# A macaron block on eight cores: output projection and second FFN moved out of the recurrence into the next slab's preparation and inverse stages

## The edit

Wo, the third layer norm and the second FFN of slab s no longer stand in chain s and s+1, but in the preparation and inverse stages of slab s+1, in the order of `BEHIND` (W output projection, N norm, T transpose, F second FFN; a and b are halves); the last four tiles trail in and behind the last chain. S, R and I become one stage P, in which queries are scaled first, VectorE alone inverts all diagonal blocks jointly, and keys are scaled in two parts. An addition in the inverse moves from VectorE to a matmul with the identity, and the norm's scaling from GpSimd to ScalarE. In PSUM, M has one set of four banks instead of two sets, and the convolution in the chain has four banks instead of two. The ring has eight slots instead of six, and the eight tiles of Wo are loaded once per slab's group of tiles (the last eight tiles share one load).

```diff
 EPS_LN = 1e-5
-RING = 6
+RING = 8
 NRA, NRE = 8, 4
...
 
-ORDER = [("B", 0)] + [(_st, _s) for _s in range(NSLAB) for _st in "MSRID"]
+ORDER = [("B", 0)] + [(_st, _s) for _s in range(NSLAB) for _st in "MPD"]
...
+BEHIND = "W0a W0b N0 W1a W1b T0 N1 W2a W2b F0a F0b T1 N2 W3a W3b N3 F1a F1b T2 F2a F2b T3 F3a F3b".split()
+LAST = NTT - 4
+
+
+def behind(sl, first, end):
+
+
+    steps = BEHIND[BEHIND.index(first):BEHIND.index(end) + 1] if sl > 0 else []
+    return [(x[0], 4 * (sl - 1) + int(x[1]), int(x[2:] == "b")) for x in steps]
+
+
+def trailing(v):
+
+
+    p, half, out = v // 2 - 1, v % 2, []
+    if LAST <= p - 1 < NTT:
+        out.append(("NT"[half], p - 1, 0))
+    if LAST <= p < NTT:
+        out.append(("W", p, half))
+    i = p - 2 + half
+    if LAST <= i < NTT:
+        out.append(("F", i, 1 - half))
+    return out
...
-        self.sst = [al("sst%d" % i, (128, 512), BF16, o1, 20576 + i * 1024) for i in range(2)]
-        self.xs = [sb("xs0", (128, 512)), al("xs1", (128, 512), F32, o1, 8192)]
-        self.xtmp = [sb("xtmp0", (128, 128)), al("xtmp1", (128, 128), F32, o1, 18432)]
-        self.xb = [[sb("xb0_%d" % i, (128, 512), BF16) for i in range(2)],
-                   [al("xb1_%d" % i, (128, 512), BF16, o1, 22624 + i * 1024) for i in range(2)]]
+        self.sst = al("sst", (128, 1024), BF16, o1, 20576)
+        self.xs = al("xs", (128, 1024), F32, o1, 10240)
+        self.xtmp = al("xtmp", (128, 256), F32, o1, 18432)
+        self.xb = [al("xb%d" % i, (128, 1024), BF16, o1, 14336 + i * 2048) for i in range(2)]
...
         self.ubf = sb("ubf", (128, 512), BF16)
-        self.oT = [sb("oT%d" % i, (128, 8 * 128), BF16) for i in range(2)]
+        self.oT = [sb("oT%d" % i, (128, 8 * 128), BF16) for i in range(4)]
...
             for ch in range(SLAB * u, SLAB * u + SLAB):
                 uses += chunk_uses(ch)
-    return uses + chunk_uses(NCH) + chunk_uses(NCH + 1)
+    return uses
+
+
+def wo_uses(group):
+
+    return [("O", group, j) for j in range(8)]
+
+
+def wo_group(p):
+
+    return min(p // 4, NSLAB - 2)
...
 def gate_bank(sl, x):
 
-    return (4, 5, 6, 7)[x] if sl == 0 else (7, 6, 7, 6)[x]
+    return 4 + x if sl == 0 else 7
 
 
 def tile_bank(sl, n):
-    return n % 4 if sl == 0 else 6 + n % 2
+    return n % 4 if sl == 0 else 3 + n % 4
...
-    elif sl > 0 and n >= 2:
-        pe_bank_evicted(e, s, sl, n - 2)
-    if sl > 0 and n == 13:
-        e.wait_ge(s.gA, at(G_A, sl, "relu"))
-    if sl > 0 and n == 18:
-        e.wait_ge(s.gA, at(G_A, sl, "lnss"))
-    if sl > 0 and n == 19:
-        e.wait_ge(s.gA, at(G_A, sl, "er"))
-    if sl > 0 and n == 22:
-        e.wait_ge(s.gA, at(G_A, sl, "cols"))
+    elif sl > 1 and n == 0:
+        e.wait_ge(s.ffV[1], 8 * (sl - 1))
...
         for hg in range(2):
-            if chl >= 2:
-                e.wait_ge(s.mA, at(M_A, ch - 2, "e%d" % hg))
+            if chl >= 1:
+                e.wait_ge(s.mA, at(M_A, ch - 1, "e%d" % hg))
             lhs = m.lhs[:, hg * 512 + c * 128:hg * 512 + c * 128 + 128]
             rhs = m.rhs[:].rearrange("k (w g c t) -> k w g c t", w=2, g=8, c=UCH)[:, :, 4 * hg:4 * hg + 4, c]
-            e.matmul(m.pp[b0 + hg].rearrange("p (w g t) -> p w g t", w=2, g=4), lhs, rhs,
+            e.matmul(m.pp[hg].rearrange("p (w g t) -> p w g t", w=2, g=4), lhs, rhs,
                      start=True, stop=True).then_inc(s.mT, 1)
         for hg in range(2):
-            if chl >= 2:
-                e.wait_ge(s.mV, at(M_V, ch - 2, "ma%d" % hg))
+            if chl >= 1:
+                e.wait_ge(s.mV, at(M_V, ch - 1, "ma%d" % hg))
             for h in range(8 * hg, 8 * hg + 8):
                 r0, c0, k0 = 64 * (h % 2), (h // 2 % 4) * 128, (h // 2) * 1024 + chl * 128
-                mm = e.matmul(m.pp[b0 + 2 + hg][r0:r0 + 64, c0:c0 + 128], m.kqs(h, chl, 0),
+                mm = e.matmul(m.pp[2 + hg][r0:r0 + 64, c0:c0 + 128], m.kqs(h, chl, 0),
                               m.kq[r0:r0 + 64, k0:k0 + 128], start=True, stop=True)
             mm.then_inc(s.mT, 1)
...
+    e.wait_ge(s.rA, done(R_A, c1))
+    e.wait_ge(s.qV, c1)
     for k in range(SLAB + 4):
...
             p, x = m.ipp[ch % 4], m.ipt[ch % 2]
+            e.matmul(m.pp[3], m.c_i128[:], m.ipb[ch % 4][:], start=True, stop=False,
+                     skip_group_check=True)
             for h in range(H):
-                mm = e.matmul(hs(m.pp[3], h), hs(p, h), hs(x, h), start=True, stop=True)
+                mm = e.matmul(hs(m.pp[3], h), hs(p, h), hs(x, h), start=False, stop=True,
+                              skip_group_check=True)
             mm.then_inc(iT[3], 1)
         ch -= 1
         if c0 <= ch < c1:
...
+        if k == 1:
+            pe_behind(e, m, s, behind(sl, "T2", "F2a"))
+        elif k == 4:
+            pe_behind(e, m, s, behind(sl, "F2b", "F2b"))
+        elif k == 6:
+            pe_behind(e, m, s, behind(sl, "T3", "F3a"))
+        elif k == 8:
+            pe_behind(e, m, s, behind(sl, "F3b", "F3b"))
...
+def pe_invert(e, m, s, sl):
+    pe_prep(e, m, s, sl)
+    pe_behind(e, m, s, behind(sl, "W0a", "F1b"))
+    pe_inverse(e, m, s, sl)
...
-        if nx < NSLAB:
             pe_projection(e, m, s, nx, n + 2)
             if chl == 5:
                 pe_key_norms(e, m, s, nx)
+        else:
+            pe_behind(e, m, s, trailing(ch))
...
+def dve_queries(e, m, s, sl):
     for i in range(SLAB):
         ch = SLAB * sl + i
-        e.wait_ge(s.rA, at(R_A, ch, "km"))
-        e.wait_ge(s.gA, done(G_A, sl + 1))
-        e.tensor_mul(gv(m.unit(m.khat, ch)), gv(m.ktm[i][:]), m.col(ch, 1)).then_inc(s.rV, 1)
         e.wait_ge(s.rT, at(R_T, ch, "qb"))
         q = m.kq[:, i * 1024:(i + 1) * 1024].rearrange("p (c w t) -> p c w t", w=2, t=64)[:, :, 1]
-        e.tensor_mul(m.qsall[:, :, i], q, gv(m.pp[4 + i % 2])).then_inc(s.rV, 1)
...
+def dve_keys(e, m, s, ch):
+    e.wait_ge(s.rA, at(R_A, ch, "km"))
+    e.wait_ge(s.gA, done(G_A, ch // SLAB + 1))
+    e.tensor_mul(gv(m.unit(m.khat, ch)), gv(m.ktm[ch % SLAB][:]), m.col(ch, 1)).then_inc(s.kV, 1)
...
+    e.memset(AP(xt.tensor, xt.offset, [xt.ap[0], [256, 4], [17, 16]]), 1.0).then_inc(sv, 1)
+    e.wait_ge(s.mL, 16 * (sl + 1))
     for j in range(15):
         n, w = 15 - j, j + 1
-        tmp = AP(tt.tensor, tt.offset, [tt.ap[0], [64, 2], [w, n], [1, w]])
-        row = AP(xt.tensor, xt.offset + 16 * (j + 1), [xt.ap[0], [256, 2], [16, n], [1, w]])
+        tmp = AP(tt.tensor, tt.offset, [tt.ap[0], [64, 4], [w, n], [1, w]])
+        row = AP(xt.tensor, xt.offset + 16 * (j + 1), [xt.ap[0], [256, 4], [16, n], [1, w]])
         e.wait_ge(sv, b + 2 + 2 * j)
-        e.tensor_mul(tmp, AP(mt.tensor, mt.offset + 17 * j + 1, [mt.ap[0], [256, 2], [1, n], [0, w]]),
-                     AP(xt.tensor, xt.offset + 16 * j, [xt.ap[0], [256, 2], [0, n], [1, w]])
+        e.tensor_mul(tmp, AP(mt.tensor, mt.offset + 17 * j + 1, [mt.ap[0], [256, 4], [1, n], [0, w]]),
+                     AP(xt.tensor, xt.offset + 16 * j, [xt.ap[0], [256, 4], [0, n], [1, w]])
                      ).then_inc(sv, 1)
         e.wait_ge(sv, b + 3 + 2 * j)
         e.tensor_sub(row, row, tmp).then_inc(sv, 1)
+        if j == 2:
+            dve_behind(e, m, s, behind(sl, "W0a", "W0a"))
+        elif j == 4:
+            dve_behind(e, m, s, behind(sl, "W0b", "W0b"))
+        elif j == 6:
+            dve_behind(e, m, s, behind(sl, "W1a", "W1a"))
+        elif j == 8:
+            dve_behind(e, m, s, behind(sl, "W1b", "W1b"))
+        elif j == 10:
+            dve_behind(e, m, s, behind(sl, "W2a", "W2a"))
+        elif j == 12:
+            dve_behind(e, m, s, behind(sl, "W2b", "W2b"))
+        elif j == 13:
+            dve_behind(e, m, s, behind(sl, "F0a", "F0a"))
     e.wait_ge(sv, b + 32)
     if sl > 0:
-        e.wait_ge(s.tD[k], 32 * sl)
-    e.tensor_copy(m.xb[k][0][:], m.xs[k][:]).then_inc(sv, 1)
-    e.tensor_copy(m.xb[k][1][:].rearrange("p (b x y) -> p b x y", b=2, x=16),
-                  m.xs[k][:].rearrange("p (b y x) -> p b x y", b=2, y=16)).then_inc(sv, 1)
-
-
-def dve_block_inverses(e, m, s, sl):
-    block_inverses(e, m, s, sl, 0)
+        e.wait_ge(s.tD[0], 16 * sl)
+        e.wait_ge(s.tD[1], 16 * sl)
+    e.tensor_copy(m.xb[0][:], m.xs[:]).then_inc(sv, 1)
+    e.tensor_copy(m.xb[1][:].rearrange("p (b x y) -> p b x y", b=4, x=16),
+                  m.xs[:].rearrange("p (b y x) -> p b x y", b=4, y=16)).then_inc(sv, 1)
...
+def dve_invert(e, m, s, sl):
+    dve_queries(e, m, s, sl)
+    dve_block_inverses(e, m, s, sl)
+    dve_behind(e, m, s, behind(sl, "F0b", "F1b"))
+    for ch in range(SLAB * sl, SLAB * sl + UCH):
+        dve_keys(e, m, s, ch)
+    dve_inverse(e, m, s, sl)
...
-            e.tensor_add(m.xs[0][:], m.pp[3], m.ipb[ch % 4][:]).then_inc(s.iQ, 1)
-            e.wait_ge(s.iQ, ch + 1)
-            e.tensor_mul(gv(m.inv(ch, YB)), gv(m.xs[0][:]), m.col(ch, 2)).then_inc(s.iY, 1)
...
+            e.tensor_mul(gv(m.inv(ch, YB)), gv(m.pp[3]), m.col(ch, 2)).then_inc(s.iY, 1)
+        if UCH < k <= SLAB:
```

(182 more changed lines are left out.)

172 lines of the change are left out of this document (68 added, 104 removed).

## What the kernel has to compute

```python
def delta_rule(q, k, v, g, beta):              # per head: 16 heads, 64 wide, state S is 64 x 64
    for t in range(2048):
        Sk = S @ k[t]
        S = exp(g[t]) * S + beta[t] * (outer(v[t], k[t]) - outer(Sk, k[t]))
        o[t] = S @ q[t]

def attn(x):
    q, k, v = (causal_dwconv4(x @ W.T, cw, cb) for W, cw, cb in (Q, K, V))   # three 1024 x 1024 projections
    g, beta = log_sigmoid(x @ Wg.T), sigmoid(x @ Wb.T)
    k = k / clip(norm(k), 1e-12);  q = q / 8
    return delta_rule(q, k, v, g, beta) @ Wo.T

def ffn(x):                                    # W_real, W_imag: 512 x 512, each from two small factors
    r, i = split(x, 2)
    return concat(r @ W_real.T - i @ W_imag.T + b_r, r @ W_imag.T + i @ W_real.T + b_i)

x = x + 0.5 * ffn(layernorm(x))
x = x + attn(layernorm(x))
x = x + 0.5 * ffn(layernorm(x))
```

## The kernel as it stood

| what | value |
| --- | --- |
| time before, median of 3 runs | 969.19 us (967.65 to 973.03) |
| profiled execution: span, which is its own time, slowest core (6) | 968.7 us |
| spans of the eight cores in it | 954.1 to 968.7 us |
| busy TensorE / VectorE / ScalarE / GpSimd | 689.3 / 646.9 / 402.3 / 402.7 us |
| chain of slab 0 / 1 / 2 (with the next slab's projection) | about 103 / 109 / 109 us |
| chain of slab 3 and what trails it | about 80 us |
| from M to chain, slab 1 / 2 / 3 | about 60 / 70 / 67 us |

### Its profile

One profiled execution on the slowest core, in us unless ns is written; L12 is line 12 of the kernel. 1 busy time (PEld: TensorE's weight loads), 2 busy tenths in 40 slices (PEclk: granted clock), 3 DMA queues, 4 the chain that ended last, 5 costly groups with the idle time before them and its releaser, 6 DMA issues.

```text
span 968.7 us, 25855 instructions; the slowest of 8 cores (954.1 to 968.7 us)
## 1 busy us (share of the span) xinstructions
PE 689.3 (71%) x9040; PEld 378.7 (39%) x9040; DVE 646.9 (67%) x1009; ACT 402.3 (42%) x709; POOL 402.7 (42%) x569
## 2 busy tenths in 40 slices
PE   4750867974746898655679999546799885367886
PEld 3320433332425444322464444224544442246542
DVE  4631663885574699866568999565589995755543
ACT  2430665642424556323344474223444643234221
POOL 6640660343156134333814343349044433480442
PEclk9985898876555799875569999655799996555999
DMA  9993986583213154242306564424066642240864
GB/s 219 113 128 135 215 272 192 171 113 110 65 27 29 46 183 146 76 152 25 42 7 199 194 197 135 118 24 44 5 198 197 196 134 77 32 34 6 251 214 145
DMA packets 154461, 117.91 MB, mean 122 GB/s; under 512 B 111812, under 2 KB 116084, under 8 KB 153174
## 3 DMA queue, kind: packets, MB, share of 16 engines
q1 hardware_dynamic: 135648, 106.71, 38.9%
q0 software_dynamic: 1792, 9.03, 8.2%
q10 hardware_dynamic: 16896, 0.53, 1.0%
HBM read 101.60 MB, written 32.05 MB: 138 GB/s over the span
## 4 chain that ended last, share of the span: by engine, by line
PE 29%; DVE 23%; issue 13%; DMA 11%; SPq 10%; another core or an unknown queue 4%; POOL 4%; ACT 3%; DVEq 1%; ACTq 1%; POOLq 0%
PE ps L436 6%; DVE cacc L811 5%; DVE cacc L809 5%; PE ps L376 4%; DMA wring<-scr_w 4%; PE ps L643 3%; PE ps L536 2%; SPq L1485 2%; DMA rhs<-scr_e 2%; DVE xs L915 2%; PE ps L543 2%; SPq L1541 2%; SPq L1515 2%; PE ps L569 2%
## 5 line engine op out<-in xcount | busy, mean ns | idle before, releaser
L436 PE MATMUL ps<-x2s,wring 128*128 128x512 bf16 x768 | 192.7, 402 | 10.7 <-DMA wring<-scr_w 10.5
L1310 POOL COPY tails<-rawt 128x3 f32<-128x3 f32 x96 | 36.6, 381 | 259.8 <-ACT rawt L1079 256.0
L1079 ACT ACTIVATE rawt<-ps 128x512 f32<-128x512 f32 x96 | 57.2, 596 | 163.7 <-PE ps L436 136.7
L436 PEld LDWEIGHTS ps<-x2s,wring 128*128 128x128 bf16 x768 | 75.7, 102 | 109.2 <-issue 47.7
L809 DVE SCALAR_TENSOR_TENSOR cacc<-rawt,cconvw,cacc 128x512 f32<-128x512 f32 x96 | 83.3, 868 | 13.9 <-ACT cacc L1080 13.6
L745 DVE BATCH_NORM_STATS2 lnst<-R 128x6 f32<-128x512 f32 x96 | 63.1, 685 | 42.9 <-DMA R<-x 37.7
L811 DVE SCALAR_TENSOR_TENSOR cacc<-rawt,cconvw,cacc 128x512 f32<-128x512 f32 x96 | 82.7, 862 | 10.4 <-DVE cacc L809 0.5
L643 PE MATMUL ps<-wring,oT 128*128 128x512 bf16 x256 | 66.0, 402 | 15.1 <-DVE R L777 12.4
L1080 ACT ACTIVATE cacc<-ps,cconvb,cconvw 128x512 f32<-128x512 f32 x96 | 74.2, 773 | 0.0
L878 DVE TENSOR_TENSOR ma<-ex,ps 128x512 bf16<-128x512 f32 x64 | 41.1, 684 | 49.0 <-PE ps L543 38.2
L354 PE MATMUL ps<-ci,xln 128*128 128x128 bf16 x384 | 31.1, 228 | 59.4 <-POOL xln L1256 52.2
(11 more groups left out here) (130 smaller groups left out, 1490.8 us busy)
## 6 DMA issues: line engine op xcount, KB each, us to landing
wring<-scr_w SPq DMA_DIRECT2D x224, 256.0 KB, 4.1
R<-x SPq DMA_DIRECT2D x16, 512.0 KB, 8.9
scr_r<-R SPq DMA_DIRECT2D x16, 512.0 KB, 7.4
R<-scr_r SPq DMA_DIRECT2D x16, 512.0 KB, 5.1
out<-R SPq DMA_DIRECT2D x16, 512.0 KB, 3.5
scr_x2t<-x2b SPq DMA_DIRECT2D x3, 1024.0 KB, 6.3
x2s<-scr_x2t SPq DMA_DIRECT2D x3, 1024.0 KB, 6.2
scr_w<-wk POOLq DMA_DIRECT2D x4, 512.0 KB, 16.0
```

What stands on the lines that cost most here:

```text
L436: mm = e.matmul(m.pp[tile_bank(sl, n)], slot[:, j * 128:(j + 1) * 128], m.x2s[:, j * 512:(j + 1) * 512], start=(j == 0), stop=(j == 7))
L1079: e.activation(raw[:, 3:515], bank, AF.Copy).then_inc(s.cvA, 1)
```

## On the chip

The kernel now needs 3.3% more time.

The kernel after takes 1001.92 us (median of 4 runs, 999.92 to 1008.32), the kernel before 969.80 us beside it: a ratio of 1.0333, 95% interval 1.0288 to 1.0378. It is slower by 32 us. In a few executions the cores of one die run at a lower granted clock and the time is some per cent longer; the ratios leave those out, the medians count them.

What follows compares the result with a forecast made beforehand. It took VectorE as the limit in the chains of slabs 0 to 2, and output projection and second FFN as pacing the last. 969 - 75 + 61 = 955 us, range 925 to 988.

Steps and rivals of the forecast that it cites:

- What the chains gain: Chains: VectorE loses 16.5 us, about 4 more added; two chains lose about 21 us each, slab 0's 15, last 80 to 62.
- What the stretches between the chains lose: Preparation and inverse between chains: 18 us more in each of slabs 1 to 3, 7 us in slab 0, 61 us.
- the loss of GpSimd's half: Block inverses: GpSimd's parallel half is gone; VectorE's 15 subtractions alone took 5.5 us.
- moved steps ahead of the store and the scatter: Block inverses: six output-projection halves and an FFN half, about 10 us, sit between dependent steps, before store and scatter.
- Twice the elements per operation: Block inverses: the joint inverse has twice the elements per operation, counted as a cost without its own size.
- The inverses gain some of it back: Inverses between chains: added products raise TensorE's clock, so the inverses regain some of the loss; no separate size.
- The other side, half clock for the moved matmuls: Stretch taking the work: TensorE stays at half clock, 128 matmuls a slab cost double, inverses wait; about 1000 us; slower 0.27.
- The late start: Block inverses: VectorE scales all queries first, so they start about 15 us later; today TensorE waits 13.8 us there instead.

## Afterwards

### Why the prediction was wrong

It said 955 us, from about 75 us gained in the chains and 61 us lost between them, and gave the slower side 0.27. The kernel takes 1001.92 us, the kernel before 969.80. Below, a stretch runs from the first product of a slab's chunk matrices to the first product of its chain, and times of stretches and chains are read from one profiled execution of each kernel.

- **What the chains gain: in keeping with the mechanism, the sum near in part by luck.** It held VectorE for the limit of chains 0 to 2 and took 15, 21 and 21 us off them, and 18 off the last. Measured: 17.1, 28.6, 26.1 and 11.1 us, 82.9 in sum; chains 1 and 2 gave 12.7 us more than that and the last 6.9 us less. It took the last chain for paced by output projection and second FFN, but the row that it gave for this shows busy times, not what paces it. VectorE's work in the chain of slab 2 fell from 97 to 72 us: about 17 us of additions and statistics are gone, and the convolution's passes take 58.6 us instead of 66.5, where 4 us had been added for that. TensorE's work there fell as much, from 94 to 68 us, and no run takes one away without the other, so that VectorE was the limit is not shown.
- **What the stretches between the chains lose: the step that failed.** It put 18 us on each of slabs 1 to 3 and 7 us on slab 0, 61 us. Measured: 37.9, 39.4, 30.8 and 10.8 us, 118.9 in sum. It named late block inverses, the loss of GpSimd's half and moved steps ahead of the store and the scatter. Both of its terms were too small:
  - The new stages. The merged preparation and inverse alone, put into the kernel before with all the moved work left in the chain, gave 1017.04 us against 969.84: a loss of 42 us in the stretches, 10 to 11 us in every slab, where 7 us was foreseen for slab 0 and no share was named for the others. **This is the main cause of the slower time**: alone it loses more than the whole change does. Before, TensorE's transposes, VectorE's half and GpSimd's half of the block inverses ran side by side in 34 us; with the new stages the preparation (18 us) and the block inverses with their transfer (25 us, TensorE, ScalarE and GpSimd idle) follow one another. With VectorE doing both halves, going back to blocks ahead of queries does not help: the stretches stayed at 85 to 90 us, since the joint steps wait for both halves to be loaded and the queries come 8 us later. Twice the elements per operation, which the prediction counted as a cost, is none: the 30 joint steps took 13.5 us, VectorE's half before 13.6.
  - The moved work. In slabs 1 to 3 it costs 342.0 us with it less 265.9 us for the new stages without it, 76 us, where about 11 us a slab was left for it. This is the larger part of the miss: 43 of 58 us. The first inverse product came 13, 15 and 14 us later, and the inverse took 14, 14 and 6 us longer. VectorE's block steps took 27 us instead of 13.5: 9.5 us of moved steps between them, near the 10 foreseen, and 5 us because the block steps themselves were slower, some of them beside GpSimd's additions and products. Putting the moved steps behind the block inverses brought nothing (1005.84 us, the same ratio of 1.0333). With most of the moved work of 12 of the 16 tiles left out, 30 of the 76 us stayed. In the chains the move was worth 84 us against those of the new stages alone, so in these stages the move itself is nearly a wash. What it would cost in the old stages was not run.
- **"The inverses gain some of it back": wrong.** It was to come from a higher clock of TensorE. The clock did rise, from 0.69 to 0.84 in the inverse of slab 2, but that inverse, from its second group of products to the chain, took 40.3 us instead of 24.9. FFN halves, transposes and the wait for their copy stand in TensorE's program order between the products. With four halves moved on into the chain it took 27.0 us, and the chain after it 4.9 us more.
- **The other side, half clock for the moved matmuls: the right side for the wrong reason.** It gave 1000 us, with the inverses waiting behind those matmuls. In the stretch of slab 2 that takes twelve of the sixteen half-tiles (eight matmuls each) the granted clock was 0.90, and nine of the twelve took 1.89 us, three 3.0 to 3.6. The last ended at 688.2 us, and TensorE then idled for 4.2 us until the block inverses had landed: that transfer, behind VectorE's late steps, held the first inverse product, and the matmuls did not.
- **The late start: right.** VectorE's first block step moved from 2.5 to 18 us behind the last chunk matrix in slab 2. But the prediction set the 13.8 us that TensorE no longer waits against it, and with the new stages alone that gain was worth nothing: TensorE then idled for 27.8 us until the block inverses had landed.

### What to carry to other kernels

An engine's idle time in a stage is room for more work only if that stage is not a chain of hand-overs: here VectorE was idle for 29 of 79 us in the stretch of slab 2, and 17 us of moved VectorE work, with the matmuls and norms that belong to it, made each stretch 20 to 29 us longer. Before a stage is rearranged to make room, ask which engines overlap in it today and which transfer they cover, and price the rearrangement apart from the work that it is to take; a slab that carries none of that work already shows it in the trace (here 10.8 us in slab 0). Work that leaves a busy stage needs slack on the path of the stage that takes it, not merely idle engines.

### What the runs showed of the hardware

VectorE's small products and subtractions with both inputs in SBUF stood still beside GpSimd's wide operations on SBUF. In slab 2 of the kernel after, VectorE and then GpSimd by time:

```profile
661.16 0.42 DVE L959 TENSOR_TENSOR xs<-xs,xtmp 128x252 f32<-128x252 f32 x1
...
662.89 2.21 DVE L955 TENSOR_TENSOR xtmp<-sst,xs 128x256 f32<-128x256 bf16 x1
665.21 1.08 DVE L959 TENSOR_TENSOR xs<-xs,xtmp 128x256 f32<-128x256 f32 x1
```

```profile
662.69 2.13 POOL L1353 TENSOR_TENSOR R<-R,cfbias 128x1024 f32<-128x1024 f32 x1 [14.80 <-ACT xln L1270]
664.78 4.76 POOL L1432 TENSOR_TENSOR ks<-ktm,cols 128x512 bf16<-128x512 bf16 x4
```

The product took 2.21 us, where one of the same shape took 0.42 us with GpSimd idle (with VectorE's moved steps put behind the block inverses): it ended at 665.10, just behind GpSimd's bias addition (664.82). The subtraction beside the key products took 1.08 us, about the length of one of those (1.19). The Trainium skill, "SBUF — State Buffer", section "Summary: rules for kernel authors", says that of a VectorE instruction with two SBUF inputs and a GpSimd instruction that reads SBUF the second to issue is blocked until the first is through; these times agree. When only the order of the queries was changed, VectorE's steps took 0.87 to 1.03 us each beside GpSimd's mask and key products, and the last two, which are also the smallest, 0.19 us once those had ended. Its half of the block inverses was 18.7 us of work there, 10.2 in the kernel before.

TensorE's granted clock stayed at 0.50, its lower level of 1.2 GHz, in the preparation of slab 2 (635 to 651 us of the kernel after), which is mostly 64 x 64 transposes, though the engine was busy for 16.00 of 16 us there. In the stretch of 128 x 512 products behind it the clock was 0.90, with TensorE busy for 26.51 of 41 us; a busy engine is not the same as a fast one.
